# Attention between columns: two heads per score product from zero-padded queries, four batches per result product from padded probabilities

## The chip, the cores and the metric

The kernel runs on one core of a Trainium2 chip. The metric is the device time of one execution in microseconds (us). TensorE multiplies matrices (PE in the profile, its weight loads PEld), VectorE is DVE, ScalarE is ACT, GpSimd is POOL, SyncE is SP and issues DMAs.

## The reference

The kernel computes a twelve-step network (attention to a context, attention between tokens, expert layers) on 64 sequences of 32 tokens with 256 features. The change is in one step, the self-attention of the last layer. Its reference, with `x` the normalised input (64 x 32 x 256), 16 heads of 64 features:

```
q = jnp.einsum('bsd,hpd->bhsp', x, q_w) + q_b
k = jnp.einsum('bsd,hpd->bhsp', x, k_w) + k_b
v = jnp.einsum('bsd,hpd->bhsp', x, v_w) + v_b
scores = jnp.einsum('bhqp,bhkp->bhqk', q, k) / jnp.sqrt(jnp.float32(P))
attn = jax.nn.softmax(scores, axis=2)                  # over the queries
ctx = jnp.einsum('bhqk,bhkp->bqhp', attn, v)
concat = ctx.reshape(ctx.shape[0], ctx.shape[1], H * P)
out = concat @ l_w.T + l_b                             # added to the residual
```

In the kernel the features lie along the partitions and the 2048 tokens along the columns. A score product puts the tokens of k on the partitions and those of q along the free axis, so that the softmax over the queries runs along the free axis, 32 columns at a time (`S` = 32).

## The kernel before, in words

`columns_attention` works on 4 blocks of 512 tokens (`BLK`) times 4 quarters of the 1024 features: 16 units u, each with two chunks c of 128 features (`CP` = 2), so four heads, and four groups g of 128 tokens (`GT`), so four batches b each.

TensorE's order is written out at the end of its function: ahead of the loop QK(0), S(0), V(0); then for each u: QK(u+1), R(u), S(u+1), V(u+1), and after every fourth unit the output product O.

- **QK** (`queries_keys`): q chunk 0 into bank 6, q chunk 1 into bank 7, then k chunk 0 into bank 6 and k chunk 1 into bank 7. Every product of a split tile is three products (high by high, high by low, low by high) through `split_products` (line 117) of 128x512. The k product of a chunk waits until ScalarE has copied q out of the same bank (`q_ready`); the q product waits until VectorE has copied v of the unit before out of it (`v_ready`).
- **S** (`scores`, line 2365): for each group, chunk, batch and half r of a chunk (one head of 64 features) one product with 64 rows and 32 columns, 64 in a unit; they are plain fp32, and the trace shows each as two MATMUL records and two LDWEIGHTS records, so 128 records.
- **V** (`values`): 24 records of 128x256 into banks 6 and 7, copied out by VectorE with a bias.
- **R** (`result`, line 2380): for each group, chunk, half and batch one product of 32 rows (the tokens of a batch) and 64 columns, 64 in a unit, 128 records.

VectorE's order for each u: `norm(u)` (sum, reciprocal, multiply, lines 2470 to 2474), `softmax(u+1)` (maximum and difference straight from the score banks, lines 2463 and 2465), `parts(u)` (two low parts of the results, line 108), `values(u+1)` (two copies, line 2482), and after every fourth unit two additions to x. ScalarE's order: copies of q and k of u+1 (line 2421), the two high parts of the results of u, the exponential of u+1. GpSimd has nothing but clearing the semaphores of the phase before, 16 of them. At the start ScalarE and VectorE split four weight matrices into high and low parts; the first two gate QK(0), the third V(0). They come in through two tiles `whole`, each of which serves two matrices.

Of the kernel before, what the change touches and what calls it, by code (L numbers as in the profile page):

```python
# [4 lines left out]
P = 128  # L5
# [2260 lines left out]
def columns_attention(core, x_parts, sources, whole, biases, out):  # L2266
# [16 lines left out]
    with ExitStack() as mem:  # L2283
# [9 lines left out]
        top, total, inv = sb("top", P, 2, 8), sb("total", P, 2, 8), sb("inv", P, 2, 8)  # L2293
        o_high, o_low = sb("o_high", P, 8, BLK, dt=F32R), sb("o_low", P, 8, BLK, dt=F32R)
        (block, v_in, l_in, w_highs, w_lows, q_made, k_made, v_made, q_ready, k_ready, v_ready,
         scores_ready, topped, centred, exped, summed, inverted, normed, out_ready, o_highs, o_lows, y_made,
         y_taken) = mem.enter_context(
            phase(core, "v_in", "l_in", "w_highs", "w_lows", "q_made", "k_made", "v_made", "q_ready",
                  "k_ready", "v_ready", "scores_ready", "topped", "centred", "exped", "summed", "inverted", "normed",
                  "out_ready", "o_highs", "o_lows", "y_made", "y_taken"))  # L2300
        rows = [whole[i % 2][:, :].rearrange("p (k m) -> p k m", k=KC if i < 3 else 8) for i in range(4)]

# [6 lines left out]
        def s_banks():  # L2309

            return core.banks8[:, 0:2, 0:8 * S]

        def o_bank(b):
            return core.psum[2 + b]
# [6 lines left out]
        def _(pe):  # L2321
# [32 lines left out]
            def scores(u):  # L2354
                pe.wait_ge(q_ready, START + CP * (u + 1))
                pe.wait_ge(k_ready, START + CP * (u + 1))
                pe.wait_ge(centred, START + u)
                for g in range(4):
                    for c in range(CP):
                        for b in range(4):  # L2360
                            at = slice(g * GT + b * S, g * GT + (b + 1) * S)
                            for r in range(2):
                                half = slice(64 * r, 64 * r + 64)
                                n = g * CP + c
                                ins = pe.matmul(s_banks()[b * S:(b + 1) * S, r, n * S:(n + 1) * S],
                                                k[u % 2][half, c, at], q[u % 2][half, c, at], start=True, stop=True)
                ins.then_inc(scores_ready, 1)

            def result(u):
                pe.wait_ge(normed, START + u + 1)  # L2370
                pe.wait_ge(v_ready, START + 2 * (u + 1))
# [21 lines left out]

            queries_keys(0)
# [12 lines left out]
        @block.scalar  # L2407
        def _(act):
            def weights_high(i):
                if i >= 2:  # L2410
                    act.wait_ge((v_in, l_in)[i - 2], START + 16)
                nc.scalar.copy(mats[i][0][:, :, :], rows[i]).then_inc(w_highs, 1)

            def queries_keys(u):
                if u >= 2:
                    act.wait_ge(scores_ready, START + u - 1)
                for made, to, ready, bias in ((q_made, q, q_ready, bq), (k_made, k, k_ready, bk)):
                    for c in range(CP):
                        m = u % UNITS * CP + c
                        act.wait_ge(made, START + CP * u + c + 1)  # L2420
                        nc.scalar.activation(to[u % 2][:, c, :], work_bank(c), ACT.Identity, bias=bias[:, m:m + 1])\
                          .then_inc(ready, 1)

            def exps(u):
                act.wait_ge(centred, START + u + 1)
                if u >= 2:
                    act.wait_ge(out_ready, START + u - 1)
                nc.scalar.activation(p[u % 2][:, :, :, :], s[:, :, :, :], ACT.Exp, scale=0.125).then_inc(exped, 1)

            def parts(u):  # L2430
                cc = u % UNITS
                act.wait_ge(out_ready, START + u + 1)
                if cc == 0 and u:
                    act.wait_ge(y_made, START + KC * (u // UNITS))
                for c in range(CP):
                    nc.scalar.copy(o_high[:, cc * CP + c, :].rearrange("p (g b s) -> p g b s", g=4, b=4),
                                   core.banks8[:, 2:6, c * 4 * S:(c + 1) * 4 * S]
                                   .rearrange("p b (g s) -> p g b s", g=4)).then_inc(o_highs, 1)

            for i in range(2):  # L2440
                weights_high(i)
            queries_keys(0)
            for i in range(2, 4):
                weights_high(i)
            exps(0)
            for u in range(TOTAL):
                if u + 1 < TOTAL:
                    queries_keys(u + 1)
                parts(u)
                if u + 1 < TOTAL:  # L2450
                    exps(u + 1)

        @block.vector
        def _(dve):
# [4 lines left out]
            def softmax(u):  # L2459
                dve.wait_ge(scores_ready, START + u + 1)  # L2460
                dve.wait_ge(exped, START + u)
                sc = s_banks().rearrange("p r (n s) -> p r n s", s=S)
                nc.vector.tensor_reduce(top[:, :, :], sc, AX, ALU.max).then_inc(topped, 1)
                dve.wait_ge(topped, START + u + 1)
                nc.vector.tensor_tensor(s[:, :, :, :], sc, bcast(top[:, :, :], S, 3), ALU.subtract).then_inc(centred, 1)

            def norm(u):
                dve.wait_ge(exped, START + u + 1)
                pu = p[u % 2][:, :, :, :]
                nc.vector.tensor_reduce(total[:, :, :], pu, AX, ALU.add).then_inc(summed, 1)  # L2470
                dve.wait_ge(summed, START + u + 1)
                nc.vector.reciprocal(inv[:, :, :], total[:, :, :]).then_inc(inverted, 1)
                dve.wait_ge(inverted, START + u + 1)
                nc.vector.tensor_tensor(pu, pu, bcast(inv[:, :, :], S, 3), ALU.mult).then_inc(normed, 1)
# [11 lines left out]
            def parts(u):  # L2486
                cc = u % UNITS
                dve.wait_ge(o_highs, START + CP * (u + 1))
                for c in range(CP):
                    to = o_low[:, cc * CP + c, :].rearrange("p (g b s) -> p g b s", g=4, b=4)  # L2490
                    low_part(nc, to, core.banks8[:, 2:6, c * 4 * S:(c + 1) * 4 * S].rearrange("p b (g s) -> p g b s", g=4),
                             o_high[:, cc * CP + c, :].rearrange("p (g b s) -> p g b s", g=4, b=4)).then_inc(o_lows, 1)
# [1066 lines left out]
```

## Time and profile before

| | |
|---|---|
| median of 3 runs | 3521.78 us (3519.72 to 3522.91) |
| profiled execution, its own time | 3525.05 us |
| its span, first to last instruction | 3523.3 us |
| PE busy in the span | 3009.6 us (85%) |
| DVE, ACT, POOL busy | 1964.7, 1283.2, 459.3 us |
| column attention, 2870.4 to 3170.9 us of the span | 300.5 us |
| in it: PE, DVE, ACT busy | 253.85, 101.95, 79.95 us |
| in it: mean granted clock | 0.89 |

The granted clock is TensorE's: 1.00 is 2.4 GHz, 0.50 is 1.2 GHz. Busy time of an engine is the union of its instructions; TensorE's records overlap in time, since products are pipelined and several can run side by side on parts of its array. A form like "128\*32 128x64" is 128 rows by 32 columns of the array, with an operand of 128 partitions by 64 elements that streams through. "issue" as a releaser is idle time in which the engine waited for nothing that the profile shows.

### The profile page before, as it was taken

How to read it: one execution, taken by the hardware profiler on the slowest of the kernel's cores; microseconds unless marked ns; L12 is line 12 of the kernel's file. 1: busy time of each engine (PE TensorE's matmuls, PEld its weight loads, DVE VectorE, ACT ScalarE, POOL GpSimd, SP SyncE). 2: the span in 40 equal slices, each digit the busy share in tenths (PEclk: the TensorE clock that was granted, in tenths of full speed). 3: DMA queues.
4: the chain of work that ended last, by engine and by line, in shares of the span. 5: the costliest groups of instructions: out<-in, count | busy, mean ns of one | idle time of the engine just before them, and what ended most of it. 6: DMA issues, size and time to landing. Idle time of an engine off the chain costs nothing. (4 is left out here: it accounts for less than half of the span.)

```text
span 3523.3 us, 100253 instructions
## 1 busy us (share of the span) xinstructions
PE 3009.6 (85%) x41123; PEld 2139.8 (61%) x41123; DVE 1964.7 (56%) x3615; ACT 1283.2 (36%) x2421; POOL 459.3 (13%) x732
## 2 busy tenths in 40 slices
PE   7779998986689997999987859698897978887999
PEld 3357774434367785777755427363574647775887
DVE  3556665845545553788846659453432543325665
ACT  2346663121144442555524420240351432213333
POOL 2223330010000000333313420000000000000000
PEclk8889999986789998999996979798998989987999
DMA  2021113300121101111100002240001510002333
GB/s 72 2 71 52 52 49 110 106 17 15 16 73 48 48 24 48 46 45 45 45 10 15 2 15 106 73 133 9 25 1 62 164 55 2 3 2 66 114 122 101
DMA packets 125874, 181.74 MB, mean 52 GB/s; under 512 B 19666, under 2 KB 94738, under 8 KB 121490
## 3 DMA queue, kind: packets, MB, share of 16 engines
q1 hardware_dynamic: 125620, 178.02, 16.8%
q8 instruction: 200, 3.28, 0.4%
q14 instruction: 54, 0.44, 0.0%
HBM read 171.21 MB, written 4.68 MB: 50 GB/s over the span
## 5 line engine op out<-in xcount | busy, mean ns | idle before, releaser
L117 PE MATMUL banks<-x_high,w_high 128*128 128x512 f32 x800 | 318.6, 398 | 32.2 <-DVEq L2032 12.9
L272 POOL TENSOR_TENSOR diag<-sb_ident,rstd 128x512 f32<-128x512 f32 x68 | 70.8, 1041 | 1991.0 <-DVE rstd L309 1971.4
L117 PE MATMUL banks<-x_low,w_high 128*128 128x512 f32 x800 | 315.5, 394 | 0.0
L117 PE MATMUL banks<-x_high,w_low 128*128 128x512 f32 x800 | 315.2, 394 | 0.0
L108 DVE TENSOR_TENSOR h_low<-h,h_high 128x512 fp32r<-128x512 f32 x232 | 159.7, 692 | 187.7 <-ACT h L1958 109.7
L232 ACT ACTIVATE sq<-cen 128x1024 f32<-128x1024 f32 x68 | 71.9, 1057 | 432.5 <-DVE cen L279 432.5
L117 PEld LDWEIGHTS banks<-x_high,w_high 128*128 128x128 f32 x800 | 152.9, 191 | 74.8 <-DVE w_low L108 9.1
L117 PE MATMUL banks<-ctx_high,w_high 128*128 128x258 f32 x512 | 158.9, 310 | 36.4 <-DVE pt L1404 18.2
L117 PEld LDWEIGHTS banks<-x_high,w_low 128*128 128x128 f32 x800 | 152.5, 191 | 33.1
L117 PEld LDWEIGHTS banks<-x_low,w_high 128*128 128x128 f32 x800 | 153.0, 191 | 30.2
L1256 PE MATMUL banks<-sb_ident,p 128*128 128x128 f32 x1024 | 140.4, 281 | 32.7 <-DVE k_t L1365 17.5
L1314 ACT ACTIVATE p<-p,neg 128x257 f32<-128x257 f32 x256 | 116.6, 503 | 120.2 <-DVE neg L1381 120.2
L1164 POOL TENSOR_TENSOR ctx_low<-ctx,ctx_high 128x514 fp32r<-128x514 f32 x128 | 153.8, 1202 | 29.6 <-ACT ctx_high L1331 25.9
L1954 ACT ACTIVATE h_high<-banks,b 128x512 fp32r<-128x512 f32 x128 | 89.1, 696 | 185.5 <-PE banks L117 179.9
L117 PE MATMUL banks<-ctx_low,w_high 128*128 128x258 f32 x512 | 147.2, 288 | 0.0
L117 PE MATMUL banks<-ctx_high,w_low 128*128 128x258 f32 x512 | 147.1, 287 | 0.0
L117 PEld LDWEIGHTS banks<-ctx_high,w_high 128*128 128x128 f32 x512 | 98.7, 193 | 67.9 <-issue 52.0
L1256 PEld LDWEIGHTS banks<-sb_ident,p 128*128 128x128 f32 x1024 | 111.1, 142 | 42.1 <-issue 22.1
L2009 DVE SCALAR_TENSOR_TENSOR y<-banks,b,gate 128x512 f32<-128x512 f32 x128 | 95.6, 747 | 65.7 <-PE banks L117 57.3
L187 PE MATMUL banks<-sb_x_T,sb_mean_w 128*128 128x512 f32 x192 | 106.3, 693 | 28.7 <-PEq L78 28.7
L1314 ACT ACTIVATE p<-banks,neg 128x257 f32<-128x257 f32 x256 | 100.8, 478 | 79.4 <-DVE neg L1381 79.4
L1365 DVE COPY k_t<-banks 128x514 f32<-128x514 f32 x128 | 88.2, 689 | 64.7 <-PE banks L117 64.7
(446 smaller groups left out, 7156.4 us busy)
## 6 DMA issues: line engine op xcount, KB each, us to landing
ctx<-in_ctx_t SPq DMA_DIRECT2D x128, 257.0 KB, 2.7
rows<-in_ctx SPq DMA_DIRECT2D x32, 1024.0 KB
gate<-scratch_gates SPq DMA_DIRECT2D x36, 512.0 KB, 4.2
gate<-scratch_gates SPq DMA_DIRECT2D x16, 1024.0 KB
w<-in_L_ffn_Wgu SPq DMA_DIRECT2D x36, 256.0 KB, 2.8
w<-in_L_ffn_w SPq DMA_DIRECT2D x16, 512.0 KB, 5.3
q<-in_L_ffn_up_weights SPq DMA_DIRECT2D x7, 1024.0 KB, 4.8
q<-in_L_ffn_down_weights SPq DMA_DIRECT2D x7, 1024.0 KB, 4.7
```

Of the source, the lines that this page charges most:

```text
L108: return nc.vector.tensor_tensor(low, x, high.bitcast(F32), ALU.subtract)
L117: ins = pe.matmul(to, w, x, start=(n == 0), stop=(n == last))
L187: ins = pe.matmul(core.psum[t % 2], core.mean_w[:, :], src[:, k, blk(t)], start=(k == 0), stop=(k == KC - 1))
L232: nc.scalar.activation(sq[:, t % 2, :, :], cen[:, :, blk(t)], ACT.Square).then_inc(squared, 1)
L272: nc.gpsimd.tensor_tensor(diag[:, t % 2, :, :], bcast(core.ident[:, :], 4), bcast(rstd[:, 4 * t:4 * t + 4], P, 2), ALU.mult).then_inc(diag ...
L1164: nc.gpsimd.tensor_tensor(ctx_low[j][:, :, 0:M], ctx_sb[j][:, :, :], ctx_high[j][:, :, 0:M].bitcast(F32), ALU.subtract).then_inc(lows, 1)
L1256: ins = pe.transpose(banks[:, 4 + u, r * P:(r + 1) * P], p[j][:, r, u * P:(u + 1) * P], core.ident[:, :])
L1314: ins = nc.scalar.activation(p[j][:, r, :], banks[:, r, 0:M] if masked else p[j][:, r, :], ACT.Exp, bias=neg[j][:, r:r + 1])
L1365: nc.vector.tensor_copy(k_t[j][:, :, :], banks[:, 4:6, 0:M]).then_inc(k_ready, 1)
L1954: nc.scalar.activation(h_high[:, t % 2, m, :], banks[:, m, :], ACT.Relu, bias=b1_sb[j][:, m:m + 1]).then_inc(h_highs, 1)
L2009: nc.vector.scalar_tensor_tensor(out=y[:, t % 2, m, :], in0=banks[:, y_at + 2 * (t % 2) + m, :], scalar=b2_sb[j][:, m:m + 1] if b2 is not ...
```

## The change

- **Scores.** q becomes one tile with two places per chunk: in place r only the partitions of half r hold q, the others are zero. One product with the 128 rows of a chunk of k and 64 columns of q (two places of 32) gives the scores of both heads of the chunk. ScalarE writes q in two halves of 64 partitions. q and k have one buffer now, not two, and the scores go into one bank, two in turn.
- **Results.** The exponential goes into a tile e of its own. The multiply of `norm` writes from it into `p_pad`, a tile of 128 columns for each head and group: the rows of batch b get their probabilities in columns 32b to 32b+31, all else stays zero. It is four multiplies, one per batch, of 32 partitions. One product with all 128 rows gives the results of the four batches of a head. `p_pad` lies in the two tiles `whole`. The results of a chunk fill one bank in plain order, two pairs of banks in turn, and their high and low parts need no rearrangement.
- **Clearing.** GpSimd zeroes the empty halves of q at the start, TensorE waits for it ahead of QK(0); it zeroes each `p_pad` when the weights that came through that tile have been split, and `norm` waits for that.

```diff
@@ tiles
-        q, k, v = two("q", P, CP, BLK), two("k", P, CP, BLK), two("v", P, 4, CP * P)
-        s, p = sb("s", P, 2, 8, S), two("p", P, 2, 8, S)
+        q, k, v = sb("q", P, CP, 2, BLK), sb("k", P, CP, BLK), two("v", P, 4, CP * P)
+        s, e = sb("s", P, 16, S), two("e", P, 16, S)
...
+        p_pad = [tile[:, :].rearrange("p (n w) -> p n w", w=GT) for tile in whole]
+
+        @block.gpsimd
+        def _(pool):
+            for r in range(2):
+                nc.gpsimd.memset(q[64 * r:64 * r + 64, :, 1 - r, :], 0.0).then_inc(q_cleared, 1)
+            for j in range(2):
+                pool.wait_ge(w_lows, START + 3 + j)
+                nc.gpsimd.memset(p_pad[j], 0.0).then_inc(p_cleared, 1)
@@ TensorE
             def scores(u):
                 pe.wait_ge(q_ready, START + CP * (u + 1))
                 pe.wait_ge(k_ready, START + CP * (u + 1))
-                pe.wait_ge(centred, START + u)
-                for g in range(4):
-                    for c in range(CP):
-                        for b in range(4):
-                            at = slice(g * GT + b * S, g * GT + (b + 1) * S)
-                            for r in range(2):
-                                half = slice(64 * r, 64 * r + 64)
-                                n = g * CP + c
-                                ins = pe.matmul(s_banks()[b * S:(b + 1) * S, r, n * S:(n + 1) * S],
-                                                k[u % 2][half, c, at], q[u % 2][half, c, at], start=True, stop=True)
+                if u >= 2:
+                    pe.wait_ge(centred, START + u - 1)
+                for g in range(4):
+                    for c in range(CP):
+                        n = g * CP + c
+                        for b in range(4):
+                            at = slice(g * GT + b * S, g * GT + (b + 1) * S)
+                            ins = pe.matmul(s_bank(u)[b * S:(b + 1) * S, n * 2 * S:(n + 1) * 2 * S], k[:, c, at],
+                                            q[:, c, :, at], start=True, stop=True)
                 ins.then_inc(scores_ready, 1)
 
             def result(u):
-                pe.wait_ge(normed, START + u + 1)
+                pe.wait_ge(normed, START + 4 * (u + 1))
                 pe.wait_ge(v_ready, START + 2 * (u + 1))
-                pe.wait_ge(o_lows, START + CP * u)
+                if u >= 2:
+                    pe.wait_ge(o_lows, START + CP * (u - 1))
                 for g in range(4):
                     for c in range(CP):
-                        n = g * CP + c
                         for r in range(2):
-                            for b in range(4):
-                                rows = slice(b * S, (b + 1) * S)
-                                at = c * 4 * S + g * S
-                                ins = pe.matmul(o_bank(b)[64 * r:64 * r + 64, at:at + S],
-                                                v[u % 2][rows, g, c * P + 64 * r:c * P + 64 * r + 64],
-                                                p[u % 2][rows, r, n, :], start=True, stop=True)
+                            feats = slice(c * P + 64 * r, c * P + 64 * r + 64)
+                            ins = pe.matmul(o_bank(u, c)[64 * r:64 * r + 64, g * GT:(g + 1) * GT], v[u % 2][:, g, feats],
+                                            p_pad[u % 2][:, 2 * (g * CP + c) + r, :], start=True, stop=True)
                 ins.then_inc(out_ready, 1)
...
+            pe.wait_ge(q_cleared, START + 2)
             queries_keys(0)
@@ ScalarE
             def queries_keys(u):
-                if u >= 2:
-                    act.wait_ge(scores_ready, START + u - 1)
...
+                act.wait_ge(scores_ready, START + u)
+                for c in range(CP):
+                    m = u % UNITS * CP + c
+                    act.wait_ge(q_made, START + CP * u + c + 1)
+                    for r in range(2):
+                        half = slice(64 * r, 64 * r + 64)
+                        ins = nc.scalar.activation(q[half, c, r, :], work_bank(c)[half, :], ACT.Identity,
+                                                   bias=bq[half, m:m + 1])
+                    ins.then_inc(q_ready, 1)
...
@@ VectorE
             def norm(u):
                 dve.wait_ge(exped, START + u + 1)
+                dve.wait_ge(p_cleared, START + u % 2 + 1)
+                if u >= 2:
+                    dve.wait_ge(out_ready, START + u - 1)
...
-                nc.vector.tensor_tensor(pu, pu, bcast(inv[:, :, :], S, 3), ALU.mult).then_inc(normed, 1)
+                for b in range(4):
+                    rows = slice(b * S, (b + 1) * S)
+                    nc.vector.tensor_tensor(p_pad[u % 2][rows, :, b * S:(b + 1) * S], e[u % 2][rows, :, :],
+                                            bcast(inv[rows, :], S, 2), ALU.mult).then_inc(normed, 1)
```

How the instructions of three engines stand now. A row is a line, an operation, its tiles and its shape; "x64" counts products of the program, and `q_49`, `p_49`, `v_49` are the tiles q, p and v, `whole_48` the tiles that now hold `p_pad`.

TensorE, before, from the last rows of QK(1) over R(0) and S(1) to the first of V(1):

```order
L117 MATMUL banks<-x_high,w_high 128x512
L117 MATMUL banks<-x_low,w_high 128x512
L117 MATMUL banks<-x_high,w_low 128x512
L2380 MATMUL banks<-p_49,v_49 64x32 x64
L2365 MATMUL banks<-q_49,k_49 32x32 x64
L117 MATMUL banks<-w_high,x_high 128x256
```

TensorE, after, at the same place:

```order
L117 MATMUL banks<-x_high,w_high 128x512
L117 MATMUL banks<-x_low,w_high 128x512
L117 MATMUL banks<-x_high,w_low 128x512
L2386 MATMUL banks<-whole_48,v_49 64x128 x16
L2373 MATMUL banks<-q,k 32x64 x32
L117 MATMUL banks<-w_high,x_high 128x256
```

The order of the steps is the same; R goes from 64 products to 16 with four times the columns, S from 64 to 32 with twice the columns.

VectorE, from `norm(0)` on (first the rows of before, then those of after):

```order
-L2470 TENSOR_REDUCE total<-p_49 128x16
-L2472 RECIPROCAL inv<-total 128x16
-L2474 TENSOR_TENSOR p_49<-p_49,inv 128x512
+L2482 TENSOR_REDUCE total<-e_49 128x16
+L2484 RECIPROCAL inv<-total 128x16
+L2488 TENSOR_TENSOR whole_48<-e_49,inv 32x16x32 x4
```

Nothing is moved; the one multiply of 128 partitions has become four of 32.

ScalarE, after, from the last high parts of a unit over one turn of the loop:

```order
L2439 ACTIVATE e_49<-s 128x512
L2427 ACTIVATE q<-banks,q_b 64x512 x4
L2433 ACTIVATE k<-banks,k_b 128x512 x2
L2447 CAST o_high<-banks 128x512 x2
L2439 ACTIVATE e_49<-s 128x512
```

Four copies of 64 partitions stand where two of 128 partitions stood; the rest of the turn is as before.

## Rows read from the trace of the kernel before

Stretches are rows of the trace's table by windows: a window of the span, its length, TensorE's busy time in it with its records in brackets, the granted clock, the DMA engines' share and GB/s. Timeline rows: start, time from the first start to the last end, engine, line, operation, array form and operand shape, count, and in square brackets the idle time before and what ended it.

**Rows 1.** The page: length of the profiled execution.

```profile
span 3523.3 us, 100253 instructions
```

**Rows 2.** Stretches: R, units 0 to 14 (stretch us, busy us, clock, DMA share, GB/s).

```profile
2898.04:2899.46 1.42, 1.42 (x131) 1.00 0.00 0
...
sum 23.66, PE 22.07; mean PE 1.47
```

**Rows 3.** Timeline of TensorE, S of units 1 and 2 (start, us, what, idle before).

```profile
2899.45 0.77 PE L2365 MATMUL banks<-q,k 64*32 64x32 f32 x66
2902.12 0.73 PE L2365 MATMUL banks<-q,k 64*32 64x32 f32 x62 [1.90 <-issue]
...
2913.32 0.29 PE L2365 MATMUL banks<-q,k 64*32 64x32 f32 x16
```

**Rows 4.** Waits, 2892 to 3152 us (us in total, times, longest).

```profile
PE banks L2365 <- issue: 29.9, 15, 2.7
```

**Rows 5.** Stretches of TensorE: S of units 1 to 15.

```profile
2926.06:2929.93 3.87, 1.48 (x132) 0.82 0.02 4
...
sum 51.50, PE 21.57; mean PE 1.44
```

**Rows 6.** Stretches of TensorE: V of units 1 to 14.

```profile
2902.78:2906.25 3.47, 3.13 (x32) 1.00 0.02 5
...
2929.92:2935.21 5.29, 5.29 (x27) 0.50 0.01 3
...
sum 60.34, PE 59.15; mean PE 4.22
```

**Rows 7.** Stretches of TensorE: QK of units 1 to 15, their sum.

```profile
sum 84.08, PE 84.07; mean PE 5.60
```

**Rows 8.** DMA queues, 2892 to 3152 us: transfers, MB, share.

```profile
q8 instruction: 37, 0.61, 1.0%
```

**Rows 9.** Stretches in another stage: products of the shape of the new scores.

```profile
1894.29:1894.94 0.65, 0.65 (x32) 1.00 0.12 25
1900.57:1901.65 1.08, 1.08 (x32) 0.50 0.05 15
```

**Rows 10.** Timeline in another stage: 128x128 on the full array.

```profile
2514.74 1.95 PE L912 MATMUL banks<-pt,v_tok 128*128 128x128 f32 x16
2516.53 0.60 PE L899 MATMUL banks<-sb_ident,p 128*128 128x128 f32 x4
```

**Rows 11.** Timeline in another stage: 128x256 on 32 columns.

```profile
2291.03 1.07 PE L1533 MATMUL banks<-rows,pt 128*32 128x256 f32 x16
2292.04 1.09 PE L1492 MATMUL banks<-sb_ident,rows 128*128 128x128 f32 x8
```

**Rows 12.** Groups by shape, whole kernel (busy us, mean ns, idle before).

```profile
L2971 DVE TENSOR_TENSOR wide<-share,sb_ident 16x512 f32<-16x512 f32 x4 | 2.5, 674 | 0.0
...
L2580 POOL MEMSET v_own<- 128x1024 f32 x2 | 1.8, 952 | 0.0
```

**Rows 13.** Timeline of unit 5: the copy of q, and the product behind it.

```profile
2963.08 0.69 ACT L2421 ACTIVATE q<-banks,q_b 128x512 f32<-128x512 f32 x1 [15.00 <-PE banks L117]
...
2964.18 0.39 PE L117 MATMUL banks<-x_high,w_high 128*128 128x512 f32 x1
```

**Rows 14.** Timeline of VectorE behind the scores of unit 1.

```profile
2902.89 0.69 DVE L2463 TENSOR_REDUCE top<-banks 128x16 f32<-128x512 f32 x1 [7.97 <-PE banks L2365]
...
2905.42 1.28 DVE L2482 TENSOR_TENSOR v<-banks,v_b 128x512 f32<-128x512 f32 x2
2906.62 0.68 DVE L2470 TENSOR_REDUCE total<-p 128x16 f32<-128x512 f32 x1
...
2907.62 0.69 DVE L2474 TENSOR_TENSOR p<-p,inv 128x512 f32<-128x512 f32 x1
```

**Rows 15.** Stretch of TensorE: from the last S to the last R.

```profile
3145.59:3152.36 6.77, 4.39 (x38) 0.75 0.01 2
```

**Rows 16.** Waits, 2850 to 3180 us.

```profile
PE banks L117 <- DVE w_low L108: 8.3, 1, 8.3
```

More of the change, by code:

```diff
@@ L2288, in two @@
             return [sb(f"{name}{j}", *shape) for j in range(2)]
-        q, k, v = two("q", P, CP, BLK), two("k", P, CP, BLK), two("v", P, 4, CP * P)
-        s, p = sb("s", P, 2, 8, S), two("p", P, 2, 8, S)
+        q, k, v = sb("q", P, CP, 2, BLK), sb("k", P, CP, BLK), two("v", P, 4, CP * P)
+        s, e = sb("s", P, 16, S), two("e", P, 16, S)
         wq, wk, wv, wl = mats = [[sb(f"w{i}_{part}", P, KC if i < 3 else 8, 4 * D if i < 3 else D, dt=F32R)
                                   for part in ("high", "low")] for i in range(4)]
-        top, total, inv = sb("top", P, 2, 8), sb("total", P, 2, 8), sb("inv", P, 2, 8)
+        top, total, inv = sb("top", P, 16), sb("total", P, 16), sb("inv", P, 16)
         o_high, o_low = sb("o_high", P, 8, BLK, dt=F32R), sb("o_low", P, 8, BLK, dt=F32R)
-        (block, v_in, l_in, w_highs, w_lows, q_made, k_made, v_made, q_ready, k_ready, v_ready,
+        (block, q_cleared, p_cleared, v_in, l_in, w_highs, w_lows, q_made, k_made, v_made, q_ready, k_ready, v_ready,
          scores_ready, topped, centred, exped, summed, inverted, normed, out_ready, o_highs, o_lows, y_made,
          y_taken) = mem.enter_context(
-            phase(core, "v_in", "l_in", "w_highs", "w_lows", "q_made", "k_made", "v_made", "q_ready",
+            phase(core, "q_cleared", "p_cleared", "v_in", "l_in", "w_highs", "w_lows", "q_made", "k_made", "v_made", "q_ready",
                   "k_ready", "v_ready", "scores_ready", "topped", "centred", "exped", "summed", "inverted", "normed",
@@ L2307, in _, with s_bank, o_bank @@
                 sp.dma_start(rows[i], chunks(sources[i])).then_inc((v_in, l_in)[i - 2], 16)
[L2309 to L2314, printed above, removed]
+        def s_bank(u):
+            return core.psum[u % 2]
+        def o_bank(u, c):
+            return core.psum[2 + 2 * (u % 2) + c]
         def work_bank(i):
@@ L2414, in queries_keys @@
             def queries_keys(u):
-                if u >= 2:
-                    act.wait_ge(scores_ready, START + u - 1)
[L2417 to L2422, printed above, removed]
+                act.wait_ge(scores_ready, START + u)
[7 more added lines that the diff above has]
+                    ins.then_inc(q_ready, 1)
+                for c in range(CP):
+                    m = u % UNITS * CP + c
+                    act.wait_ge(k_made, START + CP * u + c + 1)
+                    nc.scalar.activation(k[:, c, :], work_bank(c), ACT.Identity, bias=bk[:, m:m + 1]).then_inc(k_ready, 1)
             def exps(u):
@@ L2426, in exps @@
                 if u >= 2:
[L2427 to L2428 removed]
+                    act.wait_ge(normed, START + 4 * (u - 1))
+                nc.scalar.activation(e[u % 2][:, :, :], s[:, :, :], ACT.Exp, scale=0.125).then_inc(exped, 1)
             def parts(u):
@@ L2435, in parts @@
                 for c in range(CP):
-                    nc.scalar.copy(o_high[:, cc * CP + c, :].rearrange("p (g b s) -> p g b s", g=4, b=4),
-                                   core.banks8[:, 2:6, c * 4 * S:(c + 1) * 4 * S]
-                                   .rearrange("p b (g s) -> p g b s", g=4)).then_inc(o_highs, 1)
+                    nc.scalar.copy(o_high[:, cc * CP + c, :], o_bank(u, c)).then_inc(o_highs, 1)
             for i in range(2):
@@ L2489, in parts @@
                 for c in range(CP):
-                    to = o_low[:, cc * CP + c, :].rearrange("p (g b s) -> p g b s", g=4, b=4)
-                    low_part(nc, to, core.banks8[:, 2:6, c * 4 * S:(c + 1) * 4 * S].rearrange("p b (g s) -> p g b s", g=4),
-                             o_high[:, cc * CP + c, :].rearrange("p (g b s) -> p g b s", g=4, b=4)).then_inc(o_lows, 1)
+                    low_part(nc, o_low[:, cc * CP + c, :], o_bank(u, c), o_high[:, cc * CP + c, :]).then_inc(o_lows, 1)
             def output(t):
```

20 lines of the change are left out of this document (10 added, 10 removed).

## The prediction, made before the changed kernel had run

> **What bounds the kernel now.** One core, one execution of 3523.3 us [rows 1]. The change touches one stage, the column attention near the end (about 2870 to 3171 us), so the whole sum is made there. I read the order of work on TensorE first, then the length of each step, then what the waiting steps wait for.
>
> TensorE is always the last engine in this stage. It works through 16 units; each runs four steps one behind the other: QK (24 records of 128x512 that make q and k), R (results of the unit before), S (scores), V (24 records of 128x256 that make v). Every fourth unit adds the output product. I call the units 0 to 15. R and S are 128 records each. R of unit 0 flows, in 1.42 us [rows 2], 11 ns a record. S of unit 1 does not: after 66 records TensorE stops for 1.90 us [rows 3], and nothing is named that it waits for ("issue"). It happens in each of the units 1 to 15, 29.9 us in all [rows 4]. The 15 S steps take 51.50 us, with only 21.57 us busy [rows 5].
>
> V has two lengths [rows 6]: 3.47 us where the granted clock was 1.00 (2.4 GHz), up to 5.29 us where it was 0.50 (1.2 GHz); that slow one follows the longest S but one, of 3.87 us [rows 5], in which TensorE was busy 1.48. QK took 5.60 in the mean and was busy throughout [rows 7]. But 3.47 is not TensorE's own time either: it was busy 3.13 of it, and the rest is QK waiting for v.
>
> What is the pause? A wait on a semaphore stands at the first record of a step only, so it can't fall in the middle. The place also moves: behind record 66, then 16 [rows 3], 50 records earlier. A record is a weight load and a product, so 50 records are 100 instructions. Between 2892 and 3152 us 37 blocks of instructions were fetched [rows 8]. A unit has 24+24+128+128 records, 608 instructions; the 15 units with three output products of 48 records have 15 x 608 + 3 x 96 = 9408, 254 per block. A stop at each end of a block moves by 608 - 2 x 254 = 100 per unit: that fits. So I read the pause as TensorE running out of instructions where a block lasts only 127 x 11 ns = 1.4 us.
>
> **A rule that speaks against this.** By the Trainium skill (Runtime: NRT & Kernel Launch, Instruction fetch mechanics) the sequencer fetches the next block of 256 instructions while it works on the current one, and this is mostly hidden, since it dispatches more slowly than blocks arrive. By that the pause would be something else and stay, and the sum would be that of the first rival, not mine. No row shows the dispatch itself; but in R an instruction took 5.5 ns (1.42 us for 256) [rows 2], and it is behind such a burst that the pause falls. I follow the rows.
>
> **The change, step by step.** All at the clock of 1.00 unless said.
>
> *S.* 32 products take the place of 64; each product makes two records (2 x 64 x 16 units are the records of before), so 64 of shape 128x64 on 32 columns. The trace has this very shape elsewhere: 32 records in 0.65 us at clock 1.00, 1.08 us at 0.50 [rows 9]. That is at most 20 ns per record, 1.30 us for 64; the 0.65 holds the drain of the last record once, which will be there once for 64 too, so I take 1.15. Ends: 0.95, and 2.16 at half clock.
>
> *The pause.* R and S together fall from 512 instructions to 64 + 128 = 192, and a block of 254 now reaches over at least another 62 instructions of QK or V. It lasts at least 1.85 + 1.15 us and 31 records of V or QK more (V: 3.13 us for 24 records, so 4 us), some 7 us. In unit 1 the next block was there 1.4 + 1.90 = 3.3 us behind the boundary before. So the pause goes: 51.50 - 15 x 1.15 = **34.25 us less**.
>
> *V.* With no idle time over 1 us left in the loop I expect clock 1.00, as in the 3.47 rows. The wait for v stays in it (scores end, DVE: top, s, two o_low, v): this is what is late next, so V doesn't fall below 3.47. 60.34 [rows 6] - 14 x 3.47 = **11.76 us less**. If the clock stays as it is, nothing.
>
> *R.* 16 products take the place of 64: 32 records of 128x128 on 64 columns. No row has this shape. The nearest with 128x128 runs on the full array: 16 records from 2514.74 to the next at 2516.53, 112 ns each [rows 10]. Records on part of the columns run side by side: 16 records of 128x256 on 32 columns start the next step 1.01 us later, 63 ns each [rows 11], against 2 x 112 for that length on the full array, so four at once. Two at once gives 32 x 56 = 1.79, with its start 1.85 us. Ends: 1.42 as now, and 3.58 without overlap. 15 x 1.85 - 23.66 [rows 2] = **4.09 us more**. So the padding makes R itself slower.
>
> *QK.* q is now written in two halves of 64 partitions, and the first k product waits for both, in the same bank. Time of an operation does not fall with partitions: 16x512 on DVE took 674 ns [rows 12]. Before, the first q copy ran 0.69 us from 2963.08, and k's product began at 2964.18 [rows 13] without waiting. The second half adds about 0.6 us (two back-to-back operations take 1.28 us [rows 14]), so q is there at 2964.37, with the signal 2964.47, and k starts at about 2964.55: 0.37 us late. The second k product finds its q ready, since the first started late by as much. 15 x 0.37 = **5.55 us more**; ends 0 and 0.7 each. k's copies end under R.
>
> *DVE.* The normalisation becomes four multiplies of 32 partitions instead of one of 128: same length each [rows 12], so 3 x 0.6 = 1.8 us more. In [rows 14] scores end at 2902.78 and the multiply ends at 2908.31, 5.53 later; now 7.35. R starts no earlier than 3.47 + 5.60 + 0.37 = 9.44 us behind the scores. So it is covered by QK, with 2.1 us to spare. Only the last unit has no QK left: there R waited for the multiply: from the end of S to R were 6.77 us, of which TensorE was busy 4.39 [rows 15]; now 7.43: **0.66 us more**. TensorE has then stood idle some 4 us; I take the 1.2 GHz clock for that R, 3.6 us instead of 1.42: **2.18 us more**.
>
> *Start.* Two memsets of q (64x1024, by the nearest row 0.95 us each [rows 12]) come before TensorE's first product. TensorE waits 8.3 us for the weights there [rows 16]; uncovered they would cost 1.9 us. The memsets of the padded tiles run on POOL before the first normalisation. Double buffers for scores and results take away waits that no row shows as costing: nothing. Unit 0 gains nothing, since its V waits for weights that DVE makes later than its scores. One bank for q and k adds a wait that S of the unit before has ended long since.
>
> **Sum:** -34.25 - 11.76 + 4.09 + 5.55 + 0.66 + 2.18 = -33.5 us. The profiled execution took 3525.05 us, so 3491.5; it stands 3.3 above the median of the runs shown, 3521.78, for which I forecast **3488 us**.
>
> **The rivals.**
> 1. *The pause stays*, because it isn't the fetch or because blocks still come late. Then S loses 29.9 less and V keeps its clock: -33.5 + 29.9 + 11.8 = +8.2, **3530 us**, slower, as R, QK and the tail cost more. It decides from about 1.45 us of pause per unit. For it: no row names the fetch as the releaser. Against: the moving place and the 254 instructions per block. The rule of the Trainium skill above gives this outcome. 0.08.
> 2. *Two halves of the columns don't overlap:* R costs 3.58, 15 x 1.79 = 27 us, and 3.6 in the last R: **3519 us**. Against: [rows 11]. 0.07.
> 3. *The multiplies become the bound:* if the scattered writes, in runs of 32 at a step of 128, cost 1.5 us each instead of 0.6, R starts 10.85 us behind the scores, 1.4 late: 21 us, **3509 us**. It decides from 1.15 us each. No row writes so; the price by elements speaks against it. 0.04.
> 4. *The clock falls for R, S and V everywhere*, because many short padded products leave TensorE less busy: 15 x (1.79 + 1.15) + 14 x 1.82 = 70 us, **3558 us**. For: [rows 9] shows such products at 0.50 once. Against: they run at 1.00 there too, and R does now [rows 2]. 0.03.
>
> **How the numbers follow.** My forecast has 0.78. Its own range runs from 3473 (S 0.95, R as now, no wait in QK) to about 3500 (R 2.2, or the clock low in V of five units). Taking in the third rival gives 3474 to 3512, with 0.82 inside. No change means within 0.2%, 7 us, about what a measurement of this kernel can tell: 3515 to 3529. Faster: the forecast and the third rival, 0.82; same: the second, 0.07; slower: the first and the fourth, 0.11.
>
> **What would show it.** Right: no "issue" idle time inside S; S of some 1.15 us, R 1.85, V near 3.47 with clock 1.00, QK near 6.0 with an idle piece ahead of k; the period of a unit falls from some 15 to 12.4 us; fewer instruction blocks in the stage. Wrong: S with a pause of 2 us; R over 3 us; R waiting for the multiplies in units other than the last; V still over 4 us without any pause ahead of it.

## The result, and the profile of the changed kernel

The changed kernel took **3491.25 us** (median of 4 runs, 3489.22 to 3492.10), the kernel before, beside it, 3520.75 us (3517.73 to 3522.91): a ratio of 0.9918, with a 95% interval from 0.9904 to 0.9931. That is 29.5 us less; forecast were 33.5 less, and 3488 us. The profiled execution took 3492.1 us.

The page of the changed kernel, to be set beside [rows 1]:

```profile
span 3490.3 us, 95237 instructions
```

Now TensorE by stretches. First the kernel before: S and V of unit 0, the last R, and the stage as a whole, from the first S to the layer norm behind it.

```profile
2884.09:2892.42 8.33, 5.63 (x152) 0.80 0.02 4
3152.36:3156.33 3.97, 1.49 (x128) 0.68 0.01 4
2884.09:3170.92 286.83, 245.35 (x5033) 0.90 0.01 2
```

The changed kernel in the same view: S of units 1 to 15, R of units 0 to 14, V of units 1 to 14, QK of units 1 to 15 (first row, and the sum of each), then S and V of unit 0, the last V, the last R, the last output product, and the stage.

```profile
2897.79:2898.82 1.03, 1.03 (x66) 1.00 0.00 0
...
sum 15.45, PE 15.45; mean PE 1.03
...
2895.89:2897.79 1.90, 1.90 (x33) 1.00 0.00 0
...
sum 28.50, PE 28.50; mean PE 1.90
...
2898.82:2902.31 3.49, 3.13 (x31) 1.00 0.00 0
...
sum 48.92, PE 43.88; mean PE 3.13
...
2902.31:2908.48 6.17, 5.90 (x24) 1.00 0.01 3
...
sum 92.86, PE 89.01; mean PE 5.93
...
2880.09:2889.40 9.31, 6.39 (x89) 0.68 0.01 2
...
3108.90:3116.64 7.74, 3.13 (x31) 0.92 0.01 2
3116.64:3122.82 6.18, 3.68 (x32) 0.50 0.00 0
3122.82:3136.77 13.95, 12.77 (x48) 0.90 0.00 0
...
2880.09:3136.77 256.68, 236.55 (x2472) 0.97 0.01 1
```

What to see: S is the same length in all 15 units and TensorE is busy for all of it; V has the length of the good rows of [rows 6], at clock 1.00 in every one of the units 1 to 14; a unit without an output product takes 1.03 + 3.49 + 6.17 + 1.90 = 12.6 us (forecast: 12.4); QK, busy for 5.93 of its 6.19 us, is no longer without a gap as in [rows 7]. The stage went from 286.83 to 256.68 us, 30.15 less. In this execution it also began 4.0 us earlier than in the one before (2880.09, not 2884.09). Over the executions profiled for this study it began anywhere between 2871.6 and 2890.3, whatever the kernel. So, below, the stage's length is compared beside the total.

The longest waits of TensorE in the stage (us in total, times, longest), against [rows 4]; the others are of the first and the last unit:

```profile
PE banks L117 <- DVE v L2497: 5.1, 14, 0.4
PE banks L2386 <- DVE whole L2488: 4.6, 1, 4.6
PE banks L117 <- ACT q L2427: 3.8, 15, 0.3
```

No "issue" is left, where there were 29.9 us. What took its place is small: QK waits for v (0.36 us per unit, as in the units of before that ran at clock 1.00), k's product for the second half of q (15 times), and the last R for the multiplies. Fetched blocks of instructions, 37 in [rows 8], are 21 over a stretch of equal length and place (2892 to 3152 us):

```profile
q8 instruction: 21, 0.34, 0.6%
```

### The profile page after: what moved, and what is told of

It reads as the page before. It is cut to its first block and busy times, and to the rows that moved or that the text cites. A ratio compares the mean times of both kernels' runs of the same rounds, so it can differ in the third digit from the quotient of the medians.

```text
span 3490.3 us, 95237 instructions
## 1 busy us (share of the span) xinstructions
PE 2994.0 (86%) x38563; PEld 2120.9 (61%) x38563; DVE 1995.8 (57%) x3663; ACT 1304.5 (37%) x2453; POOL 464.7 (13%) x736
```

## The experiments

All of them compute the whole result; two add products whose output S then writes over, as said there. Runs 1 to 4 and 6 were timed once each, the others 4 or 5 times.

**1. The score part alone.** Queries padded, results as before.

```diff
-    ins = pe.matmul(o_bank(u, c)[64 * r:64 * r + 64, g * GT:(g + 1) * GT], v[u % 2][:, g, feats],
-                    p_pad[u % 2][:, 2 * (g * CP + c) + r, :], start=True, stop=True)
...
+    for b in range(4):
+        rows = slice(b * S, (b + 1) * S)
+        at = c * 4 * S + g * S
+        ins = pe.matmul(o_bank(b)[64 * r:64 * r + 64, at:at + S],
+                        v[u % 2][rows, g, c * P + 64 * r:c * P + 64 * r + 64],
+                        e[u % 2][rows, 2 * n + r, :], start=True, stop=True)
...
```

> Scores as changed (64 records), results as before (128 records of 32 rows, one multiply, no padded probabilities). Theory (TensorE runs out of instructions wherever a block of about 254 lasts well under 3.3 us): R 1.42 us, S about 1.03 us of work; R and S hold 384 instructions in 2.45 us, so two block ends fall within 3.3 us in somewhat over half of the units: pauses of 1 to 2 us in about 8 to 10 of the 15 units, inside R, inside S or at the head of V, some 10 to 17 us in all, their place moving by about 26 instructions a unit; some of the V steps behind them at half clock. Time about 3500 us (3493 to 3508). Rival (the pause belongs to the old form of the scores, 64 rows by 32 columns): no pause at all, R 0.5 us shorter than in the changed kernel, about 3482 us.

Measured: 3512.4 us (before: 3519.85), the stage 268.77 us, 18.06 less than before. The total lies above what was expected; in this execution the stage began at 2890.29, later than in any other. The pauses stay, in 14 of the 15 units where 8 to 10 were expected; their sum, 16.6 us, is within the 10 to 17. S, the two pieces of it in units 1 to 4 (start, us, what, idle before):

```profile
2907.50 0.30 PE L2369 MATMUL banks<-q,k 128*32 128x64 f32 x2
2908.25 1.09 PE L2369 MATMUL banks<-q,k 128*32 128x64 f32 x62 [0.44 <-issue]
...
2920.34 0.42 PE L2369 MATMUL banks<-q,k 128*32 128x64 f32 x15
2921.15 0.89 PE L2369 MATMUL banks<-q,k 128*32 128x64 f32 x49 [0.39 <-issue]
...
2933.04 0.64 PE L2369 MATMUL banks<-q,k 128*32 128x64 f32 x29
2935.14 0.75 PE L2369 MATMUL banks<-q,k 128*32 128x64 f32 x35 [1.47 <-issue]
...
2946.85 0.86 PE L2369 MATMUL banks<-q,k 128*32 128x64 f32 x42
2949.13 0.54 PE L2369 MATMUL banks<-q,k 128*32 128x64 f32 x22 [1.42 <-issue]
```

The place of the pause can be counted. A unit has here 24 + 24 + 128 + 64 records, 480 instructions. The trace also lists TensorE's waits on semaphores, 5 in a unit, which the prediction's count left out: 485. With blocks of 256 (its 254 came from that count; the part on the pause, below, shows the 256) the second block ends 512 - 485 = 27 instructions, 13 to 14 records, later in each unit. The pause stands behind record 2, 15, 29 and 42: 13, 14 and 13 later. In the kernel before, with 613 instructions in a unit, it moved 50 records the other way [rows 3], as 613 - 512 = 101 says. The waits of the stage sum the pauses up:

```profile
PE banks L2369 <- issue: 16.6, 14, 2.0
```

**2. The result part alone.** Probabilities padded, q in one copy of 128 partitions, the old 128 score records.

```diff
-    ins = pe.matmul(s_bank(u)[b * S:(b + 1) * S, n * 2 * S:(n + 1) * 2 * S], k[:, c, at],
-                    q[:, c, :, at], start=True, stop=True)
...
+    for r in range(2):
+        half = slice(64 * r, 64 * r + 64)
+        n = g * CP + c
+        ins = pe.matmul(s_banks()[b * S:(b + 1) * S, r, n * S:(n + 1) * S],
+                        k[half, c, at], q[half, c, at], start=True, stop=True)
```

> Results as changed (32 records on 64 columns, padded probabilities, four multiplies), scores as before (128 records of 64 rows by 32 columns, q copied in one piece). Theory: R 1.90 us, S 1.2 us of work, QK back to 5.6 us since q is copied in one operation. S holds 256 instructions in 1.2 us, but R ahead of it only 64 in 1.9 us: a block end in S is late only where the one before fell at the very start of S or the end of R: pauses in a third to a half of the units, 4 to 10 us in all. Time about 3490 us (3484 to 3500). Rival (the pause belongs to the old form of the scores): a pause of some 2 us in each of the 15 units, 30 us in all, V at half clock behind them, about 3525 us.

Measured: 3488.48 us, the stage 249.94 us. S as it was written before runs without a pause in 14 of the 15 units, in 1.22 us. So the old form of the scores does not cause the pause; it is the 256 instructions of R ahead of the 256 of S that do. What is left are three stops at S, two of them in unit 0, and one in V. In the units 1 to 15 that is two stops and 1.9 us, fewer than the third to a half of the units and the 4 to 10 us that were expected. One of the two in unit 0 stands ahead of S's first record, where the changed kernel waits 0.9 us for k:

```profile
PE banks L2372 <- issue: 4.1, 3, 2.4
PE banks L117 <- issue: 1.1, 1, 1.1
```

The one in unit 3 stands three records ahead of the end of S, so that a block that ends there lay almost wholly in S:

```profile
2923.62 1.26 PE L2372 MATMUL banks<-q,k 64*32 64x32 f32 x125
2925.70 0.25 PE L2372 MATMUL banks<-q,k 64*32 64x32 f32 x3 [0.82 <-issue]
```

**3 and 4. Time or instructions?** Into the changed kernel, ahead of each S, go products that S writes over: in the third run 80 of one column each (320 instructions), in the fourth 7 full ones (28 instructions), which take longer.

```diff
+    for j in range(80):
+        b = j % 4
+        pe.matmul(s_bank(u)[b * S:(b + 1) * S, j:j + 1], k[:, 0, b * S:(b + 1) * S], q[:, 0, 0, 0:1],
+                  start=True, stop=True)
```
```diff
+    for j in range(7):
+        pe.matmul(s_bank(u)[:, 0:GT], k[:, 0, 0:P], q[:, 0, 0, 0:GT], start=True, stop=True)
```

> The changed kernel with 80 products of one column (160 records, 320 instructions) ahead of each S, into the bank that S then overwrites: as many instructions for R and S as before the change. Theory: the filler itself lasts 1.2 to 1.6 us a unit, and the pauses come back although scores and results have their new forms: 1 to 2 us in most of the 15 units, 15 to 25 us in all, and V at half clock behind some of them. Time 3491 plus 20 to 25 for the filler, 15 to 25 for pauses and 0 to 10 for the clock: 3530 to 3548 us. Rival (pauses come from the form of the old products or their banks): filler alone, 3511 to 3516 us, no idle time with issue as its releaser.

> The control of the one before: the changed kernel with 7 products of 128x128 on the full array (14 records, 28 instructions) ahead of each S, about the same time in few instructions. Both theories: 14 x 112 ns = 1.6 us a unit, no pause, V at 3.49 us and full clock: 3491 + 16 x 1.6 = 3516 us (3512 to 3520).

Measured: 3554.58 us with the many, 3514.3 with the few. With the many, the pause is back, in new forms of product (the 64-column scores of L2377 and the filler of L2370):

```profile
PE banks L2377 <- issue: 19.0, 9, 2.4
...
PE banks L2370 <- issue: 8.1, 4, 2.3
...
PE banks L117 <- issue: 1.9, 2, 1.1
```

The pauses fall in filler and S of 12 of the 15 units (and of unit 0), and in V of two more. Filler and S of unit 1, V behind them, and filler and S of unit 7, which has no pause in them:

```profile
2901.64:2907.12 5.48, 3.05 (x226) 0.79 0.02 3
2907.12:2912.10 4.98, 4.98 (x28) 0.54 0.02 3
3014.43:3016.80 2.37, 2.37 (x226) 1.00 0.03 7
```

With the few, filler and S of unit 1, and V:

```profile
2907.51:2910.30 2.79, 2.79 (x80) 1.00 0.00 0
2910.30:2913.79 3.49, 3.13 (x31) 1.00 0.02 5
```

The few take longer than the many without their pause (2.79 against 2.37 us), and no unit pauses. So it is the number of instructions in the stretch, not its length or its padding, that brings the pause. In most units the slow clock of V comes with it: in the third run V ran at 0.54 behind the 2.4 us of pause in unit 1, and at 0.53 to 0.74 in 9 of the 12 units with a pause in filler or S; behind pauses of 1.77, 1.93 and 1.81 us (units 2, 3 and 6) it ran at 1.00, as it did in every unit of the fourth run. The third run's time is above what was expected: its stage took 314.81 us, 58.1 more than the changed kernel's, of which 50.6 are in filler and S (66.02 us in the 15 units for 15.45; without pauses and at clock 1.00 it would have been 15 x 1.34 = 20.1) and 9.9 in V. I had priced two things too low: the pauses, 29.0 us by the rows above where 15 to 25 were expected, and the slow clock, which reached filler and S too: they were busy for 41.2 us in the 15 units, against 15 x 2.37 = 35.6 at clock 1.00. The fourth run's stage took 282.59 us, 25.9 more, for 15 x 1.76 = 26.4 in filler and S; its time is within the range expected.

**5. Keys first.** In the changed kernel the k product runs ahead of the q product from unit 1 on, so that what waits for a copy waits for one operation of 128 partitions, and q's two halves end under the work that follows.

```diff
-    for n, (w, done) in enumerate(((wq, q_made), (wk, k_made))):
+    pairs = [(wq, q_made, q_ready, 1), (wk, k_made, k_ready, 2)]
+    if u:
+        pairs.reverse()
...
```

> The changed kernel with the k products (and copies) ahead of the q products in every unit but the first. Theory (QK is 0.57 us longer than before because the product that follows in the same bank waits for two copies of q): a k copy is one operation, and the two copies of q then end under R, 1.5 us behind QK against 0.33 + 1.9 us: QK back to 5.6 us, 15 x 0.57 = 8.5 us less than the changed kernel, about 3483 us. Rival (the longer QK comes from something else, the single buffers or the switch of forms): QK stays near 6.17 us, 3491 us.

Measured: 3482.96 us (4 runs, 3476.04 to 3485.31), ratio 0.9894 (0.9873 to 0.9914). QK is back at 5.65 us, without a gap (84.77 us in the 15 units, busy for 84.76).

The stage took 248.81 us, 7.9 less than the changed kernel's. So what QK had lost was the price of waiting for the two halves.

**6. Banks of its own for v.** One pair of banks for the results instead of two, and the free pair for v, so that QK of the next unit need not wait until v is read out.

```diff
-            return core.psum[2 + 2 * (u % 2) + c]
+            return core.psum[2 + c]
+        def v_bank(i):
+            return core.psum[4 + i]
...
```

> The changed kernel with the results in one pair of banks (2, 3) and v in banks of its own (4, 5). Theory (0.6 us of V is the first q product waiting for v to leave bank 6): V falls from 3.49 to 2.9 us, 14 or 15 x 0.6 = 8 to 9 us less, about 3482 us; R doesn't wait for the multiplies, which end 7.4 us behind the scores against 9.0. Rival (the double buffer of the results is needed): R waits for the low parts and the gain is lost.

Measured: 3475.47 us (one run), the stage 248.63 us, 8.05 less than the changed kernel's. The total is 15.8 us less, where about 9 were expected: in this execution the stage also began 8.5 us earlier, at 2871.63, which isn't the edit's doing as far as any run shows. V is TensorE's own time now:

```profile
2914.45:2917.43 2.98, 2.98 (x31) 1.00 0.02 5
```

R waits for nothing in the units but the last, so the second pair of result banks had taken away no wait that cost time; as v's it does.

**7. Both of these.** Edits 5 and 6 together.

> Both edits at once: keys first, v in banks of its own. Theory: both gains add up, 8.5 + 8.5 to 9 us, about 3474 us (3471 to 3479); the period of a unit is 2.9 + 5.6 + 1.9 + 1.03 = 11.4 us, and R starts 8.5 us behind the scores, 1 us behind the end of the multiplies. Rival (VectorE becomes the bound with so little slack): R waits for the multiplies in most units, and less than 14 us come of it.

Measured: 3474.32 us (4 runs, 3467.95 to 3478.40), ratio 0.9874 (0.9852 to 0.9896); the stage took 241.44 us. TensorE waits within the units for nothing; in the whole stage the only waits are

```profile
PE banks L2393 <- DVE whole L2501: 4.6, 1, 4.6
PE banks L117 <- DVE w_low L108: 2.9, 1, 2.9
PE banks L117 <- DVE o_low L108: 2.5, 1, 2.5
...
PE banks L2381 <- ACT k L2443: 0.9, 1, 0.9
```

all of them in the first or the last unit.

**8 and 9. The result part with banks for v, and alone, timed.** Edit 2 with edit 6, and edit 2.

> The changed results, the old scores, and v in banks of its own (results in one pair). Theory: the gains add, 3.47 to 2.98 us in V, 14 to 15 units, 7 to 8 us less than the run beside it; a pause now and then stays, 3 to 5 us in all: about 3477 us, as fast as both edits on the whole change (3474) within 4 us. Rival: with V shorter, blocks end closer together and more pauses come back, less than 4 us are gained.

> The kernel with the changed results and the old scores once more, timed in five rounds, since its single look was at 3488.5 us, under the whole change. Theory: the part on the scores takes little off S (1.22 to 1.03 us, 15 x 0.19 = 2.9 us) and costs 15 x 0.57 = 8.5 us in QK, while the pauses left by the old scores are about 5 us only once the results are short: this half alone is some 5 to 7 us faster than the whole change, 3482 to 3488 us, ratio to the kernel before 0.989 to 0.991. Rival (the single look was a lucky one): same as the whole change, 0.992.

Measured: 3476.72 us, ratio 0.9883 (0.9867 to 0.9900), with banks for v; 3483.8, ratio 0.9902 (0.9886 to 0.9919), without. The stages took 245.25 and 251.93 us. Against run 7 the score part is worth 3.8 us of stage (245.25 - 241.44), once the k product no longer waits for q's second half; by the times this isn't shown, since the two intervals overlap.

**10 to 12. Side by side on one chip:** the whole change, the result part alone, and run 7.

> The whole change once more, beside the results part alone and the fastest version on one chip. Both theories: ratio to the kernel before of about 0.992 (3491 us measured).

> The results part alone, directly beside the whole change. Theory (the score part costs more in QK, 15 x 0.57 = 8.5 us, than it gives in S, 15 x 0.19 = 2.9 us): some 5 to 7 us (0.15 to 0.2%) below the whole change, ratio about 0.990, QK 5.62, S 1.22 with a pause in one or two units. Rival (the score part is worth its cost, since it takes the last pauses away, and the two differ by chance alone): ratio 0.992 or more, no lower than the whole change.

> The whole change with the key product ahead of the query product and with banks of v's own. Theory (both waits cost TensorE time in each unit: 15 x 0.55 and 14 x 0.52 us): 14 to 16 us below the whole change of this job, ratio about 0.9875. Rival (the earlier figure was a favourable chip): less than 10 us below.

Measured (medians; ratio and interval; the stage in the profiled execution):

| kernel | us | ratio | stage us |
|---|---|---|---|
| whole change | 3491.34 | 0.9918 (0.9904 to 0.9931) | 256.71 |
| result part alone | 3487.42 | 0.9910 (0.9896 to 0.9925) | 251.82 |
| whole, keys first, banks for v | 3471.99 | 0.9863 (0.9847 to 0.9879) | 241.45 |

Run 7's version is the fastest, 19.4 us under the whole change, more than the 14 to 16 expected, while its stage is 15.3 us shorter. The whole change and the result part alone can't be told apart by their times: they differ by 3.9 us where 5 to 7 were expected, and their intervals overlap. By the stage they can: 249.94, 251.93 and 251.82 us in three executions without the score part, 256.68 and 256.71 in two with it. The score part gives 15 x 0.19 = 2.9 us in S and the last pauses, and takes 0.57 us per unit in QK.

## Why the prediction was right, and where it was off

By its own steps, in the stage, with the sums of [rows 2, 5 to 7] and the fences above:

| step (us) | forecast | measured |
|---|---|---|
| S and the pause, 15 units | -34.25 | 15.45 - 51.50 = -36.05 |
| V, 14 units | -11.76 | 48.92 - 60.34 = -11.42 |
| R, 15 units | +4.09 | 28.50 - 23.66 = +4.84 |
| QK, 15 units | +5.55 | 92.86 - 84.08 = +8.78 |
| last V to R | +0.66 | 7.74 - 6.77 = +0.97 |
| last R | +2.18 | 6.18 - 3.97 = +2.21 |
| S and V of unit 0 | 0 | 9.31 - 8.33 = +0.98 |
| last output product | 0 | 13.95 - 14.58 = -0.63 |
| sum | -33.5 | -30.3 (the stage: -30.15) |

**The pause** was the instructions running out, as argued from its place. The waits name no releaser, but the pause follows the count of instructions: it moves by the 13 to 14 records per unit that the count gives (run 1), all but goes when one of the two steps of 256 instructions is thinned (run 2), comes back with 320 short ones and not with 28 long ones (runs 3 and 4). And the trace has the fetch itself among its DMA packets: a block of instructions is one transfer of 16384 bytes on queue q8. Between the first record of S in unit 1 of the kernel before and the end of its stop there is just one (first row); the next two rows are stretches of TensorE, from the transfer's start to the stop, and from its landing to the first instruction behind the stop:

```profile
q8 instruction: 1, 0.02, 2.8%
...
2899.66:2900.22 0.56, 0.56 (x66) 1.00 0.13 29
...
2900.86:2902.12 1.26, 0.00 (x0) 1.00 0.00 0
```

The same times for other stops (us; "goes on" is the first weight load or product behind the stop):

| stop | transfer begins | lands | TensorE stops | goes on | behind the landing |
|---|---|---|---|---|---|
| before, unit 1 | 2899.66 | 2900.86 | 2900.22 | 2902.12 | 1.26 |
| run 1, unit 1 | 2905.53 | 2906.92 | 2907.80 | 2908.24 | 1.32 |
| run 1, unit 3 | 2932.59 | 2933.74 | 2933.68 | 2935.14 | 1.40 |
| run 2, unit 3 | 2923.36 | 2924.31 | 2924.87 | 2925.70 | 1.39 |
| run 3, unit 1 | 2903.30 | 2904.68 | 2903.69 | 2906.12 | 1.44 |

Behind the first score record of the stage, the kernel before and the runs 1 to 3 have 20, 14, 3 and 15 stops of over 0.25 us without a named releaser. All 52 end 1.24 to 1.57 us behind the landing of a block. Within each of the four kernels they lie whole multiples of 256 instructions apart, and counted from the program's first instruction they leave the same remainder in all four. At the 14 stops of over 1 us among those of [rows 4] 3.30 to 4.12 us passed from the first instruction of one block to the first of the next, while the last instruction of the block had started 1.23 to 1.37 us behind its first. By the same count 19 blocks end in the changed kernel's stage, none with a stop; the shortest lasted 7.88 us, where "some 7 us" were forecast. The Trainium skill (Runtime: NRT & Kernel Launch, Instruction fetch mechanics) says that the fetch is mostly hidden behind the dispatch; in the steps R and S of this kernel it was not, with 29.9 us of pauses in 15 units [rows 4]. The first rival, which that rule gives, is out.

**S** was 1.03 us, not 1.15: 16 ns a record, while the row it was taken from had the drain of the last record in a group of half the length [rows 9].

**V** came to 3.49 us at clock 1.00, as said, and is held there by the wait for v. Run 6 shows that wait's price: 2.98 without it.

**R** was 1.90 us, 59 ns a record where [rows 10] has 112 on the full array. The two halves of the columns do run side by side, and the second rival is out.

**QK is the term that was mis-sized**, 8.78 us for 5.55, about the whole of what the forecast missed by (3.4 in the stage). S, 1.8 us better than forecast, hid part of it. The step that was off is the one on the second half of q, which was to add about 0.6 us and make k's product start 0.37 us late. TensorE's records around that place in unit 2, and at the last V and R (start, us, what, idle before):

```profile
2904.90 0.39 PE L117 MATMUL banks<-x_high,w_low 128*128 128x512 f32 x1
2905.55 0.47 PE L117 MATMUL banks<-x_high,w_high 128*128 128x512 f32 x1 [0.26 <-ACT q L2427]
2905.86 0.39 PE L117 MATMUL banks<-x_low,w_high 128*128 128x512 f32 x1
...
3111.75 0.28 PE L117 MATMUL banks<-w_high,x_low 128*128 128x256 f32 x1
3116.64 3.68 PE L2386 MATMUL banks<-whole,v 128*64 128x128 f32 x32 [4.61 <-DVE whole L2488]
```

and ScalarE's copies of q's first pair of halves:

```profile
2904.02 1.38 ACT L2427 ACTIVATE q<-banks,q_b 64x512 f32<-64x512 f32 x2 [2.98 <-PE banks L117]
```

A pair on ScalarE takes 1.38 us, so the second half adds 0.69 to the 0.69 of [rows 13]; the 1.28 was a pair on VectorE [rows 14]. Records follow each other 0.23 us apart; here the next comes 0.65 later, 0.42 us late. And the product that starts anew takes 0.31 us to its second record instead of 0.23, 0.08 more, which no step had. That is 0.50 of the 0.59 per unit. Of the rest 0.3 us in all stand in unit 1, whose QK took 6.50 us at a mean clock of 0.94; where the remaining 0.06 per unit goes isn't settled. Run 5, where k's product no longer waits for q, gives 8.1 of the 8.8 us back: QK 5.65.

**The multiplies** did not become the bound. VectorE behind the scores of unit 1:

```profile
2898.96 0.69 DVE L2473 TENSOR_REDUCE top<-banks 128x16 f32<-128x512 f32 x1 [4.89 <-PE banks L2373]
...
2903.68 2.83 DVE L2488 TENSOR_TENSOR whole<-e,inv 32x512 f32<-32x512 f32 x4
```

They end at 2906.51, 7.69 us behind the scores (forecast: 7.35), and R starts at 2908.48: 2.0 us to spare, with 2.1 forecast. The groups by shape have what a half or a quarter of the partitions costs on each engine:

```profile
L2427 ACT ACTIVATE q<-banks,q_b 64x512 f32<-64x512 f32 x64 | 43.7, 684 | 84.2 <-PE banks L117 83.4
L2488 DVE TENSOR_TENSOR whole<-e,inv 32x512 f32<-32x512 f32 x64 | 43.7, 683 | 2.1
```

That is 0.68 us each, as one operation of 128 partitions took [rows 13, 14]. The third rival is out. So is the fourth: every S, R and V of the units 1 to 14 ran at clock 1.00.

**The tail** went as said: R of the last unit waited 4.6 us for the multiplies (the last row of TensorE's fence above) and then ran at clock 0.50, 3.68 us instead of 1.49.

**The start** was costed at nothing and took 0.98 us: V of unit 0 waits for its weights, as said, but then took 5.29 us where it had taken 4.17; the granted clock over S and V of unit 0 was 0.68, and 0.80 before. In the kernel before TensorE had stopped for 2.7 us inside S there and then went on; here it waited 2.9 us behind S.

## What to carry to other kernels

Where TensorE stops in the middle of a run of small products and nothing is named that it waits for, count its instructions (weight loads, products and waits on semaphores), and see whether the stops stand 256 apart, or whether their place moves from one pass of the loop to the next by the remainder of that count. Then look among the DMA packets for the block that landed just before TensorE went on. If it is so, thin out the densest step, even with products that are padded with zeros and take TensorE longer: here R took 4.84 us more in 15 units, against 36.05 and 11.42 us less in S and V. And split only what pays: each part alone shortened the stage (run 1 by 18.06 us, run 2 by 36.9), but once the results were padded, padding the scores cost more, in an extra copy on the path to the next product, than it gave, until the order of two products was turned round.

## What the runs showed that I had not expected

- Half of the change is as good as all of it. The result part alone took a stage of 250 to 252 us, against 256.7 with both; by the times alone the two can't be told apart.
- What sets the length of a pause is when the block's transfer began. The pause of unit 1 lasted 1.90 us in [rows 3] and 0.44 in run 1, though the block ahead of it was short in both (its instructions started within 1.34 and 1.48 us): in run 1 the transfer began 2.27 us ahead of the stop, not 0.56, and TensorE went on 1.32 us behind its landing, as against 1.26. Why a transfer begins earlier in one place than in another these runs don't settle.
- An engine's pair of operations is its own: two of 512 elements a partition took 1.38 us on ScalarE and 1.28 on VectorE, though one took 0.69 on either.
- The place in time at which the stage begins differs by 18.7 us between executions (2871.6 to 2890.3), more than several of the terms above; comparing the stage by its own length showed effects that the totals of single runs don't. What moves its beginning isn't shown.
